# Summing a batch two steps behind its look-ups in a graph network kernel

### Which function is being tuned?

```python
def _rgcn(x, edge_index, edge_type, weight, self_weight, bias):
    src, dst = (edge_index[0], edge_index[1])
    seg_rd = edge_type * num_nodes + dst
    deg = jax.ops.segment_sum(jnp.ones_like(dst), seg_rd, num_segments=N_REL * num_nodes)
    norm = 1.0 / jnp.maximum(deg, 1.0)[seg_rd]
    hw = jnp.einsum('nd,rdo->rno', x, weight)
    msg = hw.reshape(N_REL * num_nodes, -1)[edge_type * num_nodes + src]
    out = jax.ops.segment_sum(msg * norm[:, None], dst, num_segments=num_nodes)
    return out + x @ self_weight + bias

def _gat_layer(x, src, dst, W, a_src, a_dst, b, heads, concat):   # 8 heads of 64 in the first two layers
    h = (x @ W).reshape(n, heads, -1)
    al_src = jnp.sum(h * a_src[None], axis=-1)
    al_dst = jnp.sum(h * a_dst[None], axis=-1)
    e = jax.nn.leaky_relu(al_src[src] + al_dst[dst], NEG_SLOPE)
    emax = jax.ops.segment_max(e, dst, num_segments=n)
    ex = jnp.exp(e - emax[dst])
    den = jax.ops.segment_sum(ex, dst, num_segments=n)
    alpha = ex / (den[dst] + 1e-16)
    out = jax.ops.segment_sum(h[src] * alpha[:, :, None], dst, num_segments=n)
    ...
```

### What was edited?

PE sums batch b - 2 in step b, after the four look-ups of batch b; the last two batches are summed behind the loop. The bank offset of a visit is made ahead of its own sum and no longer for all four visits at once. An entry of the packed list holds the windows of batch b - 2 and of batch b, each as a first window and three steps, where it held one window and seven steps; the list is made with fewer VectorE operations and has one entry more. Buffers and the other engines' loops are as before.

```diff
-        step_pack = sb("step_pack", [P, NB + 1], I32)
+        step_pack = sb("step_pack", [P, NB + 2], I32)
...
         def windows_of(eng, b):
...
-            found = [packed & (2 ** PASS_BITS - 1)]
-            for k in range(2 * BATCH - 1):
-                found.append(found[-1] + ((packed >> (PASS_BITS + k)) & 1))
-            return [nc.s_assert_within(eng.snap(w), 0, WINDOWS - 1, skip_runtime_bounds_check_because="the packed list holds windows only")
-                    for w in found]
+            found = []
+            for at_bit in (0, BATCH_BITS):
+                found.append((packed >> at_bit) & (2 ** PASS_BITS - 1) if at_bit else packed & (2 ** PASS_BITS - 1))
+                for k in range(BATCH - 1):
+                    found.append(found[-1] + ((packed >> (at_bit + PASS_BITS + k)) & 1))
+            windows = [nc.s_assert_within(eng.snap(w), 0, WINDOWS - 1, skip_runtime_bounds_check_because="the packed list holds windows only")
+                       for w in found]
+            return windows[:BATCH], windows[BATCH:]
...
-                    def sum_rows(b, s, r, turn, found):
+                    def sum_row(b, s, r, turn, found, k):
                         cols, halves = (D, 1) if what == "norm" else (HALF, 2)
-                        bank_of = [nc.s_assert_within(pe.snap((w & 1) << 10), 0, 1024, skip_runtime_bounds_check_because="one bit") for w in found]
+                        bank = nc.s_assert_within(pe.snap((found[k] & 1) << 10), 0, 1024, skip_runtime_bounds_check_because="one bit")
+                        if k % 2 == 0:
+
+                            pe.wait_ge(sem("sums_free"), found[k + 1] + (at["sums_free"] + 1))
+                            pe.sem_inc(sem("sum_begun"), 1)
...
+                        pe.wait_ge(sem("weighted"), at["weighted"] + b * BATCH + k + 1)
+                        for x in range(halves):
+                            row = rows_g[:, r * BATCH + k, 0:D] if what == "norm" else rows_w[:, s, k, x * HALF:(x + 1) * HALF]
+                            last = pe.matmul(flat_banks[:, bass.ds(bank + 512 * x, cols)], onehot[:, s, k, :], row,
+                                             start=False, stop=True, skip_group_check=True)
+                        last.then_inc(sem("sum_ready"), 1)
+
+                    def visit(b, s, r, turn):
+                        two_ago, this = windows_of(pe, b)
+                        if not later(b, 2):
+                            look_up(b, s, this, range(BATCH))
+                            return
+                        if LOOK_UPS_FIRST:
+                            look_up(b, s, this, range(BATCH))
                         for k in range(BATCH):
...
+                            sum_row(b - 2, s, (r - 2) % 3, turn - (r < 2), two_ago, k)
+                            if not LOOK_UPS_FIRST:
+                                look_up(b, s, this, (k,))
...
-                    def visit(b, s, r, turn):
-                        found = windows_of(pe, b)
-                        if later(b, 1):
-                            look_up(b, s, found[BATCH:])
-                            sum_rows(b - 1, 1 - s, (r - 1) % 3, turn - (r == 0), found[:BATCH])
-                        else:
-                            look_up(b, s, found[:BATCH])
...
                     def last_sums(b, s, r, turn):
-                        found = windows_of(pe, b)
-                        sum_rows(b - 1, 1 - s, (r - 1) % 3, turn - (r == 0), found[:BATCH])
+                        for x in range(2):
+                            two_ago, _ = windows_of(pe, b + x)
+                            for k in range(BATCH):
+                                sum_row(b - 2 + x, (s + x) % 2, (b - 2 + x) % 3, (b - 2 + x) // 3, two_ago, k)
```

More of the change, by code:

```diff
@@ L55 @@
 AT_ONCE = 2
+LOOK_UPS_FIRST = True
 BATCHES = 2 + -(-(-(-TILES // UNROLL) - 2) // UNROLL) * UNROLL
@@ L70 @@
 WINDOW_BITS, PASS_BITS, BANK_BITS = C_WINDOWS.bit_length(), WINDOWS.bit_length(), RING.bit_length() - 1
+BATCH_BITS = PASS_BITS + BATCH - 1
 STORE_LAG = 4
@@ L390, in windows_of @@
             packed = eng.value_load(step_pack[0:1, b:b + 1] if isinstance(b, int) else step_pack[0:1, bass.ds(b, 1)],
-                                    min_val=0, max_val=2 ** (PASS_BITS + 2 * BATCH - 1) - 1)
-            found = [packed & (2 ** PASS_BITS - 1)]
-            for k in range(2 * BATCH - 1):
-                found.append(found[-1] + ((packed >> (PASS_BITS + k)) & 1))
-            return [nc.s_assert_within(eng.snap(w), 0, WINDOWS - 1, skip_runtime_bounds_check_because="the packed list holds windows only")
-                    for w in found]
+                                    min_val=0, max_val=2 ** (2 * BATCH_BITS) - 1)
+            found = []
[6 more added lines that the diff above has]
+            return windows[:BATCH], windows[BATCH:]
         def loop_batches(eng, body):
@@ L1061, in _, with look_up @@
                     flat_banks = banks[:, :, :].rearrange("p k c -> p (k c)")
[L1063 to L1068, removed]
+                    def look_up(b, s, found, rows):
+                        for k in rows:
+                            if k == 0:
+                                if later(b, 2):
+                                    pe.wait_ge(sem("joined"), at["joined"] + b - 1)
+                                pe.wait_ge(sem("onehot_turned"), at["onehot_turned"] + b + 1)
@@ L1069, in look_up @@
                             last = pe.matmul(banks[:, 4 + s, k * n_values:(k + 1) * n_values], onehot_t[:, s, k * P:(k + 1) * P],
                                              values[:, bass.ds(found[k], 1), 0:n_values], start=True, stop=True)
-                        last.then_inc(sem("looked_up"), 1)
-                    def sum_rows(b, s, r, turn, found):
+                            if k == BATCH - 1:
+                                last.then_inc(sem("looked_up"), 1)
+                    def sum_row(b, s, r, turn, found, k):
@@ L1074, in sum_rows @@
                         cols, halves = (D, 1) if what == "norm" else (HALF, 2)
-                        bank_of = [nc.s_assert_within(pe.snap((w & 1) << 10), 0, 1024, skip_runtime_bounds_check_because="one bit") for w in found]
-                        for k in range(BATCH):
[L1077 to L1089, removed]
@@ new lines, in sum_row @@
+                        if k % 2 == 0:
+                            pe.wait_ge(sem("sums_free"), found[k + 1] + (at["sums_free"] + 1))
+                            pe.sem_inc(sem("sum_begun"), 1)
+                        if what == "norm" and k == 0:
+                            for q in range(BATCH):
+                                pe.wait_ge(sem(f"gathered{r * BATCH + q}"), at[f"gathered{r * BATCH + q}"] + turn * 16 + 16)
+                        pe.wait_ge(sem("weighted"), at["weighted"] + b * BATCH + k + 1)
@@ L1329, in _ @@
             by_batch = window_f[:, :].rearrange("p (b v) -> p b v", v=BATCH)
[L1330 to L1343, removed]
-            for k in range(BATCH - 1):
-                tt(step_of[:, 0:1], by_batch[:, 0:1, k + 1], by_batch[:, 0:1, k], ALU.subtract)
-                step(dve.scalar_tensor_tensor(out=packed[:, 0:1], in0=step_of[:, 0:1], scalar=float(2 ** (PASS_BITS + k)), in1=packed[:, 0:1],
-                                              op0=ALU.mult, op1=ALU.add))
+            packed, of_one, step_of = group_f[:, 0:NB + 2], visit_dst[:, 0:NB], visit_type[:, 0:NB]
+            step(dve.tensor_copy(of_one, by_batch[:, 0:NB, 0]))
+            for k in range(BATCH - 1):
+                tt(step_of, by_batch[:, 0:NB, k + 1], by_batch[:, 0:NB, k], ALU.subtract)
+                step(dve.scalar_tensor_tensor(out=of_one, in0=step_of, scalar=float(2 ** (PASS_BITS + k)), in1=of_one, op0=ALU.mult, op1=ALU.add))
+            step(dve.memset(packed[:, 0:2], 0.0))
+            step(dve.tensor_copy(packed[:, 2:NB + 2], of_one))
+            step(dve.scalar_tensor_tensor(out=packed[:, 0:NB], in0=of_one, scalar=float(2 ** BATCH_BITS), in1=packed[:, 0:NB], op0=ALU.mult, op1=ALU.add))
             step(dve.tensor_copy(step_pack[:, :], packed))
```

### Where does the old version spend its time?

The page is one execution under the profiler, slowest core; times in us unless marked ns, Lnnn a source line. Parts: engine busy times, 40 slices in busy tenths (PEclk is TensorE's granted clock), DMA queues, the critical chain, the costliest instruction groups (busy, mean ns, idle before and its releaser), DMA issues.

```text
span 5507.5 us, 100732 instructions
## 1 busy us (share of the span) xinstructions
PE 3977.2 (72%) x18840; PEld 2932.7 (53%) x18841; DVE 3584.7 (65%) x9165; ACT 936.5 (17%) x2494; POOL 2465.0 (45%) x2488
## 2 busy tenths in 40 slices
PE   6555557995555555496788888884788888884787
PEld 3321115864444444375566666664566666663787
DVE  8969995213444444524777777774577777777698
ACT  8702452021000000024000000002100000001554
POOL 0000000006777777500766667660476676662343
PEclk9979999995555555598999999997899999997899
DMA  2001236753333333272877777770577777772233
GB/s 59 2 2 49 92 115 250 283 201 77 78 77 76 76 77 76 52 277 82 239 222 224 224 222 224 224 202 29 171 227 223 224 223 224 223 223 75 104 130 103
DMA packets 329494, 820.44 MB, mean 149 GB/s; under 512 B 66784, under 2 KB 186544, under 8 KB 316593
## 3 DMA queue, kind: packets, MB, share of 16 engines
q0 software_dynamic: 155136, 489.97, 31.4%
q1 hardware_dynamic: 174257, 329.20, 18.0%
HBM read 748.34 MB, written 70.61 MB: 149 GB/s over the span
## 4 chain that ended last, share of the span: by engine, by line
PE 61%; issue 18%; DVE 13%; ACT 5%; DMA 2%; DVEq 1%; ACTq 0%; POOL 0%; SPq 0%; POOLq 0%
PE banks L1087 36%; PE banks L1069 8%; PE banks L964 7%; PE banks L1128 3%; PE banks L942 3%; DVE arena L1384 2%; DVE arena L1163 2%; DVE arena L1595 1%; DVE arena L1598 1%; DVE x_cur L1429 1%; ACT arena L688 1%; ACT arena L693 1%; DVE arena L1381 1%; PE banks L1042 1%; PE banks L859 1%
## 5 line engine op out<-in xcount | busy, mean ns | idle before, releaser
L1087 PE MATMUL banks<-arena 128*128 128x260 f32 (+1 forms) x8080 | 2004.3, 408 | 296.0 <-issue 279.4
L1087 PEld LDWEIGHTS banks<-arena 128*128 128x128 f32 x8080 | 1603.6, 221 | 533.4 <-issue 351.8
L641 POOL DMA_INDIRECT arena<-att_table,visit_src x1616 | 1528.0, 946 | 682.3 <-issue 399.5
L641 POOL DMA_INDIRECT arena<-rel_table,visit_rel_row x808 | 766.9, 949 | 1526.4 <-DVEq L1627 1258.9
L1682 DVE TENSOR_TENSOR arena<-arena,banks 128x1024 f32<-128x1024 f32 x808 | 949.9, 1217 | 42.2
L1069 PE MATMUL banks<-parts,arena 128*128 x2424 | 457.5, 195 | 555.3 <-issue 328.7
L1069 PEld LDWEIGHTS banks<-parts,arena 128*128 128x128 bf16 x2424 | 234.8, 99 | 924.3 <-issue 919.4
L1644 DVE TENSOR_REDUCE looked_up_values<-banks 128x64 f32<-128x192 f32 (+1 forms) x606 | 195.6, 323 | 689.6 <-PE banks L1069 689.6
L797 ACT ACTIVATE arena<-banks 128x260 f32 (+3 forms) x125 | 40.2, 363 | 3171.9 <-PE banks L1087 3171.9
L1670 DVE TENSOR_TENSOR arena<-banks,visit_dst 128x512 f32<-128x512 f32 x404 | 278.8, 690 | 246.4 <-PE banks L1087 246.4
L942 PE MATMUL banks<-arena 128*128 128x400 f16 x1184 | 280.0, 346 | 201.1 <-DVE arena L1384 114.2
(11 more groups left out here) (283 smaller groups left out, 3919.1 us busy)
## 6 DMA issues: line engine op xcount, KB each, us to landing
arena<-c_matrix SPq DMA_DIRECT2D x36, 3200.0 KB, 10.6
arena<-visit_rows SPq DMA_DIRECT2D x606, 128.0 KB, 3.3
arena<-c_matrix SPq DMA_DIRECT2D x28, 1600.0 KB, 7.0
c_matrix<-arena SPq DMA_DIRECT2D x200, 200.0 KB, 1.9
arena<-att_table,visit_src POOLq DMA_INDIRECT x1616, 3.9
rel_table<-arena SPq DMA_DIRECT2D x26, 512.0 KB, 2.7
att_table<-arena SPq DMA_DIRECT2D x52, 256.0 KB, 2.0
arena<-rel_table,visit_rel_row POOLq DMA_INDIRECT x808, 2.5
```

What stands on the lines that cost most here:

```text
L641: pool.indirect_dma_start(rows_g[:, n % ROW_SLOTS, 0:cols], None, table, bass.IndirectOffsetOnAxis(ap=index[:, n:n + 1], axis=0)).then_inc ...
L1087: last = pe.matmul(flat_banks[:, bass.ds(bank_of[k] + 512 * x, cols)], onehot[:, s, k, :], row, start=False, stop=True, skip_group_check=True)
```

### How long did it take before?

| | before |
|---|---|
| time, median of 3 runs | 5516.3 us (5510.02 to 5527.4) |
| profiled execution, its time | 5509.36 us |
| profiled execution, its span | 5507.5 us |
| PE busy | 3977.2 us (72%) |
| VectorE (DVE) busy | 3584.7 us (65%) |
| GpSimd (POOL) busy | 2465.0 us (45%) |
| ScalarE (ACT) busy | 936.5 us (17%) |
| sums, L1087, PE | 8080 instructions, 2004.3 us |
| look-ups, L1069, PE | 2424 instructions, 457.5 us |

### Did it help?

The kernel now needs 5.0% more time.

The changed kernel took 5790.07 us (median, 5778.48 to 5804.97) against 5516.6 us before (four executions each): a ratio of 1.0505, 95% interval [1.0489, 1.052], about 273 us slower. The forecast was 5455 us.

What follows compares the result with a forecast made beforehand. The tensor engine was taken to pace the attention passes at 5.34 us a step, with gathers allowing no step under 5.0 us. Saving 0.15 us x 202 batches x 2 passes = 61 us gave 5455 us, range 5395 to 5525.

Steps and rivals of the forecast that it cites:

- The extra distance removes no wait of PE: Attention passes: sums never wait for VectorE, so the longer distance between look-up and sum removes no wait; no saving claimed.
- The register work ahead of the sums shrinks by 0.15 us a step: PE's sequencer, attention passes: bank offsets leave the 0.43 us gap before the sums, making it about 0.28 us; 61 us saved.
- VectorE's 4.25 us from one-hot to turn fit a 5.34 us step: Attention passes: VectorE's weighing starts after a step's sums, yet its 4.25 us stays under 5.34 us; about 0.9 us slack.
- The way to the other side: Attention passes: late gathers stretch the later weighing until look-ups wait; 0.15 us a step, 61 us, 5575 us; slower 0.18.
- The relational pass does not move: Relation pass: held by gathers, 79 in 100 us, so it should not move.

### Why was the prediction wrong?

In a step of an attention pass PE makes four look-ups for one batch and then the sums of an older one; VectorE makes a one-hot matrix, weighs the rows into one of two buffers and makes the transposed one-hot (the turn) that the next look-ups need.

The measured outcome first: 5790 us for 5517, 5% slower, because two things met. Summing two batches behind keeps both buffers of weighted rows occupied until the end of a step (the hold), so VectorE starts its weighing, and the turn that the next look-ups need, only after a step's sums. And PE's wait of about 1 us for that turn is followed by sums partly at the low clock in 175 of 180 cases, mostly 5.2 to 5.5 us for 3.77 us of work. (The clock has the two levels 1.2 and 2.4 GHz; the granted clock was 0.69 in one such set of sums and 1.00 in the short ones, and in 1000 us of a pass it is 0.84 where it was 0.98.) The slow sums free the buffers late, and two steps on PE waits again, in 180 of 180 cases: a rhythm of 12.0 us for two steps that were 10.7 us. At 0.65 us a step and 202 steps that is an estimate of 131 us a pass; the two passes grew by 134 and 145 us.

- *The extra distance removes no wait of PE.* Right: in the chain of waits of the kernel before PE waited for nothing but issue.
- *The register work ahead of the sums shrinks by 0.15 us a step, 61 us in all, since the four bank offsets move out of the gap there.* Wrong. In the trace of the kernel before, no instruction of PE stands on the source line that makes the four offsets, and one register instruction of its own stands at each of the 4040 matmul calls of the sums: the offsets were made at their own sums already, so there was nothing to move. The change put more work into the gap in its place: the wait for a free bank, twice a batch and first of all in that gap, has 1233 register instructions before the change and 5454 after it. The gap grew from 0.43 to about 0.70 us, and the look-ups ended sooner by about as much. The step in undisturbed stretches is 5.34 us in both kernels, and with the new register code but the old distance the kernel took 5509 us against 5508 us before. PE's register, branch and semaphore instructions are about as many as before, 31,343 and 31,388 in the whole launch. That it is they that set the step is likely, but no run changed their number. The array's work does not set it: adding 0.86 us of matmuls to every step left it at 5.35 us. A gap in the chain of waits was taken for a cost that could be removed by itself.
- *VectorE's 4.25 us from one-hot to turn fit a 5.34 us step, with 0.9 us of slack.* This is the step that failed. The 4.25 us was right to the hundredth (5.34 - 4.25 is 1.09 us of slack, a little more than was written), and the slack is there as long as PE takes its even 5.34 us a step. But after slow sums the next look-ups and sums are ready and run in 0.26 + 3.77 us, less than the 4.25 us; PE then comes to its wait before the turn is done, and waits 0.91 us where no wait was counted.
- *The clock was not in the sum.* The kernel before had 30 slow sums (granted clock 0.98, about 5.46 us each), and they cost next to nothing: two steps with one took 10.74 us, for 10.69 us without. With the hold, their length is on the path.
- *The way to the other side, the weighing stretched by late gathers at 5575 us.* It had the right place, the look-ups waiting for the weighing, but not the cause: the gathers took 62% of GpSimd's time, with idle time to spare, and the cost, 0.15 us a step or 61 us (5577 us by its own sum), was under a quarter of the real one.
- *The relational pass does not move.* Right within a few microseconds: 78 gathers in 100 us for 79, and 1037 us from VectorE's first weighing in the pass to its last for 1035.

What shows it: with a third buffer, which ends the hold and leaves PE's program alone, the kernel took 5517 us. With the hold left and two unused matmuls of 256 columns in PE's wait in each step, the granted clock was 1.00 and it took 5527 us. With 8 columns in place of 256 it took 5599 us: slow sums, 50 of them, still brought the wait, but 49 of those 50 waits were followed by sums at full speed, so what breaks the rhythm is the clock behind the wait and not a shift of PE. With the look-ups between the sums, so that PE has sums to do while VectorE turns, 5506 us. Each of the two conditions without the other costs next to nothing: steps of 5.34 us with the hold at the high clock, two steps in 10.74 us with slow sums and no hold.

The Trainium skill, in "TensorE: Matmul & The Clock Gate", section "Part 1: The HAM clock gate (the "warmup" mystery)", says of the array that "the default state is throttled, and activity releases the throttle". The trace agrees: with the wait filled the passes ran at a granted clock of 1.00, with the wait idle at 0.84. The section "HAM oscillation — how this bites in real kernels" of that page of the Trainium skill tells of a kernel that falls to the low clock anew at every wait for a DMA. The trace here shows the same with a wait of about 1 us for VectorE, in 175 of 180 cases, and the lower clock brings about the next such wait.

Left open: why the clock is kept behind 5 of the 180 waits, what starts a first slow sum, which of PE's instructions set the 5.34 us, and the 10 us that stay with a third buffer, of which one execution puts 7 us ahead of the attention passes.

### What carries over to other kernels?

When a consumer is moved later, list the buffers that it frees and ask who starts later for it; work out the circle over as many steps as there are buffers, not the average step, and with each engine's shortest time between two waits and not its mean. A wait of about a microsecond on PE is to be priced with the clock that follows it: here sums of 5.1 to 6.8 us in place of 3.77 us. Where it can't be avoided, work that waits for nobody should stand ahead of it: with each look-up behind a sum of the older batch, and no longer all four ahead of the sums, the kernel took 5506 us for 5790 us.

### What was not expected of the hardware?

Useless work made the kernel faster: two f32 matmuls of 256 columns a step, 0.86 us, brought 5790 us to 5527 us. And slow sums were free in the kernel before: 5.46 us in place of 3.77 us, with two steps at 10.74 us (median) for 10.69 us, since PE's array, with 0.86 us of room in a step, did not set the 5.34 us.
